# Graph layer with experts: raw rows stored and normalised per block, weights laid out by partition, output rows stored last

## The diff under test

The rows are stored to `z_d` as they are, by ScalarE's queue while the tiles are transposed, in the place of the stores to `out`. Two more columns behind the gates hold each row's scale and bias, and VectorE normalises each fetched block by them. The scaling in place is gone. The stores to `out` go last in SyncE's queue, behind all weights, and the first indirect add waits for them. W1 and W2 are laid out on the host so that a partition's part of an expert is one piece of 8 KB.

```diff
-ZA = 15
...
+ZG = NE + 2
+ZW = C + ZG
...
-        gates = sb("gates", [128, NE * NT])[0:T, :].rearrange("p (t e) -> p t e", t=NT)
+        gates = sb("gates", [128, ZG * NT])[0:T, :].rearrange("p (t e) -> p t e", t=NT)
+        rz, zbias = gates[:, :, NE], gates[:, :, NE + 1]
...
             def load_w2(e):
-                sp.dma_start(W2[:, e, :, :], io["W2"][e].rearrange("(k p) c -> p k c", p=128)).then_inc(w2_in, 16)
+                sp.dma_start(W2[:, e, :, :], io["W2"][e]).then_inc(w2_in, 16)
...
             for e in range(NE):
-                sp.dma_start(W1[:, e, :, :], io["W1"][e].rearrange("(k p) h -> p k h", p=128)).then_inc(w1_in, 16)
+                sp.dma_start(W1[:, e, :, :], io["W1"][e]).then_inc(w1_in, 16)
             load_w2(7)
             sp.wait_ge(n_x, 8)
             load_w2(3)
-
-            z_t = io["z_d"].rearrange("(t p) c -> p t c", p=T)
-            for u in (0, 3, 1, 4, 2):
-                t = 5 * u
-                if t < ZA:
-                    sp.wait_ge(z_put, t + 5)
-                else:
-                    sp.wait_ge(z_put2, t + 5 - ZA)
-                sp.dma_start(z_t[0:112, t:t + 5, 0:C], X[0:112, t:t + 5, :]).then_inc(z_out, 16)
-                sp.dma_start(z_t[112:T, t:t + 5, 0:C], X[112:T, t:t + 5, :]).then_inc(z_out, 16)
-            sp.wait_ge(g_ready, 1)
-            sp.dma_start(z_t[0:112, :, C:ZW], gates[0:112, :, :]).then_inc(g_out, 16)
-            sp.dma_start(z_t[112:T, :, C:ZW], gates[112:T, :, :]).then_inc(g_out, 16)
             sp.wait_ge(n_x, NT)
             for e in range(4, 7):
                 load_w2(e)
+            out_t = io["out"][0:N, :].rearrange("(t p) c -> p t c", p=T)
+            for u in range(5):
+                t = 5 * u
+                sp.dma_start(out_t[0:112, t:t + 5, :], X[0:112, t:t + 5, :]).then_inc(base_out, 16)
+                sp.dma_start(out_t[112:T, t:t + 5, :], X[112:T, t:t + 5, :]).then_inc(base_out, 16)
...
-            pool.wait_ge(z_tr, NT)
-            pool.wait_ge(zb_ready, 1)
-            pool.wait_ge(base_out, 32 * (NT // 5))
-            for t in range(ZA, NT):
-                P.tensor_scalar(X[0:T, t, :], X[0:T, t, :], rz[:, t:t + 1], zbias[:, t:t + 1], ALU.mult, ALU.add).then_inc(z_put2, 1)
             pool.wait_ge(l_idx, 1)
             pool.wait_ge(z_out, 32 * (NT // 5))
             pool.wait_ge(g_out, 32)
...
                 pool.wait_ge(m_y, b + 1)
+                if b == 0:
+                    pool.wait_ge(base_out, 32 * (NT // 5))
                 need(pool, added, 16 * b)
...
             def ex_x(b, s, r):
-                pe.wait_ge(xs_in[s], 16 * (r + 1))
+                need(pe, m_xn, b + 1)
...
+            z_t = io["z_d"].rearrange("(t p) c -> p t c", p=T)
             for t in range(NT):
                 act.wait_ge(z_tr, t + 1)
                 need(act, z_lg, t - 1)
                 nc.scalar.activation(zT[t % 2], ps[:, t % 2, 0:256].rearrange("p (k n) -> p k n", k=2)[:, :, 0:T], ACT.Copy).then_inc(z_T, 1)
                 if t % 5 == 4:
-                    act.dma_start(out_t[0:112, t - 4:t + 1, :], X[0:112, t - 4:t + 1, :]).then_inc(base_out, 16)
-                    act.dma_start(out_t[112:T, t - 4:t + 1, :], X[112:T, t - 4:t + 1, :]).then_inc(base_out, 16)
+                    act.dma_start(z_t[0:112, t - 4:t + 1, 0:C], X[0:112, t - 4:t + 1, :]).then_inc(z_out, 16)
+                    act.dma_start(z_t[112:T, t - 4:t + 1, 0:C], X[112:T, t - 4:t + 1, :]).then_inc(z_out, 16)
...
-            act.wait_ge(zb_ready, 1)
-            act.wait_ge(base_out, 32 * (NT // 5))
-            for t in range(ZA):
-                nc.scalar.activation(X[0:T, t, :], X[0:T, t, :], ACT.Identity, bias=zbias[:, t:t + 1],
-                                     scale=rz[:, t:t + 1]).then_inc(z_put, 1)
             act.wait_ge(row_in, 8)
             nc.scalar.activation(e21, e21, ACT.Exp).then_inc(row_out, 1)
...
                 act.wait_ge(l_hot, g + 1)
                 nc.scalar.activation(owner[g % 2][:, 0:n, 1, :, :], owner[g % 2][:, 0:n, 0, :, :], ACT.Copy, scale=pone[0:T, :]).then_inc(l_own, 1)
+                if g == 0:
+                    act.wait_ge(g_ready, 1)
+                    act.dma_start(z_t[0:112, :, C:ZW], gates[0:112, :, :]).then_inc(g_out, 16)
+                    act.dma_start(z_t[112:T, :, C:ZW], gates[112:T, :, :]).then_inc(g_out, 16)
...
-                V.tensor_copy(wcol[:, s:s + 1], xsb[s][:, C:ZW][:, ds(e, 1)]).then_inc(m_wc, 1)
+                V.tensor_copy(wcol[:, s:s + 1], xsb[s][:, C:C + NE][:, ds(e, 1)]).then_inc(m_wc, 1)
+
+            def normalise(s, r):
+                v.wait_ge(xs_in[s], 16 * (r + 1))
+                V.tensor_scalar(xsb[s][:, 0:C], xsb[s][:, 0:C], xsb[s][:, C + NE:C + NE + 1], xsb[s][:, C + NE + 1:ZW],
+                                ALU.mult, ALU.add).then_inc(m_xn, 1)
+
+            normalise(0, 0)
             v.wait_ge(w1_in, 16 * NE)
             expert_in(0, 0)
+            normalise(1, 0)
 
             def expert_v(b, s, r):
                 if not isinstance(b, int) or b + 1 < TB:
                     expert_in(b + 1, (s + 1) % 4)
-            over(v, TB, 4, expert_v, ahead=1)
+                if not isinstance(b, int) or b + 2 < TB:
+                    normalise((s + 2) % 4, r + (s + 2) // 4)
+            over(v, TB, 4, expert_v, ahead=2)
...
-              np.asarray(L0_ffn_ln_g).T, np.asarray(L0_ffn_ln_b).T, L0_ffn_W1,
-              np.asarray(L0_ffn_b1).reshape(NE, 8, 128).transpose(2, 1, 0), L0_ffn_W2, L0_ffn_b2]
+              np.asarray(L0_ffn_ln_g).T, np.asarray(L0_ffn_ln_b).T, np.asarray(L0_ffn_W1).reshape(NE, 2, 128, H).transpose(0, 2, 1, 3),
+              np.asarray(L0_ffn_b1).reshape(NE, 8, 128).transpose(2, 1, 0), np.asarray(L0_ffn_W2).reshape(NE, 8, 128, C).transpose(0, 2, 1, 3), L0_ffn_b2]
```

More of the change, by code:

```diff
@@ L54 @@
 TB = (2 * N + NE * 127) // 128
-ZW = C + NE
+ZG = NE + 2
+ZW = C + ZG
 LA = [0, 3, 6, 9, 12, 13]
@@ L169, in build @@
         ones3 = cut(64, BF16)
-        (rstd, s1, nrm, sq_h, sq_s, cc_, epsc, zbias, o2, f2, tmpa, tmpb, tmpc, rz, wgt1, wgt2, scl, hbias, rs1,
+        (rstd, s1, nrm, sq_h, sq_s, cc_, epsc, zb_, o2, f2, tmpa, tmpb, tmpc, rz_, wgt1, wgt2, scl, hbias, rs1,
          root) = [cut(NT)[0:T, :] for _ in range(20)]
@@ L271, in build @@
         W1b = [a.rearrange("p (k h) -> p k h", k=2) for a in (D[:, 2 * H:4 * H], ED[:, 0:2 * H])]
-        xsb = [ED[:, 3040 + ZW * s:3040 + ZW * s + ZW] for s in range(4)]
+        xsb = [ED[:, 2880 + ZW * s:2880 + ZW * s + ZW] for s in range(4)]
         cut = cutter(A[:, NE * (2 * H + C // 2):])
@@ L343, in build @@
         tok_slots = sem("token_slots_ready")
-        zb_ready, z_put, z_put2, z_out, g_ready, g_out = sem("z_bias_ready"), sem("z_scaled"), sem("z_scaled_pool"), sem("z_stored"), sem("gates_ready"), sem("gates_stored")
+        z_out, g_ready, g_out = sem("z_stored"), sem("gates_ready"), sem("gates_stored")
         base_out = sem("out_base_stored")
@@ L350, in build @@
         m_w1, dve_go = sem("m_w1"), sem("dve_go")
-        m_wc = sem("m_wc")
+        m_wc, m_xn = sem("m_wc"), sem("m_rows_normalised")
         added = sem("expert_added")
@@ L923, in _ @@
                 select(b)
-            out_t = io["out"][0:N, :].rearrange("(t p) c -> p t c", p=T)
+            z_t = io["z_d"].rearrange("(t p) c -> p t c", p=T)
             for t in range(NT):
@@ L1361, in _ @@
             chain(V.tensor_tensor(rz, rz, rstd, ALU.mult))
-            V.scalar_tensor_tensor(zbias, mean_, -1.0, rz, ALU.mult, ALU.mult).then_inc(zb_ready, 1)
+            chain(V.scalar_tensor_tensor(zbias, mean_, -1.0, rz, ALU.mult, ALU.mult))
             lift = [T, NT, NE]
@@ L1434, in gate_columns @@
                 chain(V.tensor_tensor(t2, oh2, wgt2.unsqueeze(2).to_broadcast(lift), ALU.mult))
-                V.tensor_tensor(gates, t1, t2, ALU.add).then_inc(g_ready, 1)
+                V.tensor_tensor(gates[:, :, 0:NE], t1, t2, ALU.add).then_inc(g_ready, 1)
             def block_experts():
```

## What the kernel has to compute

```python
def reference(x, src, dst, edge_weight, ...):
    xn = _layernorm(x, axis=-1)
    x = x + _L0_gnn_ref(xn, src, dst, edge_weight, ...) + _L0_mix_ref(xn[None], ...)[0]
    x = x + _L0_ffn_ref(_layernorm(x, axis=-1)[None], ...)[0]
    return x

def _L0_ffn_ref(x, Wr, br, ln_g, ln_b, W1, b1, W2, b2):
    logits = xt @ Wr + br
    top_p, top_idx = jax.lax.top_k(softmax(logits), 2)
    weights = top_p / top_p.sum(axis=-1, keepdims=True)
    xn = (xt - mu) * jax.lax.rsqrt(var + LN_EPS)
    xe = xn[None] * ln_g[:, None] + ln_b[:, None]
    h = gelu(einsum('end,edh->enh', xe, W1) + b1[:, None])
    y = einsum('enh,ehd->end', h, W2) + b2[:, None]
    out = (weights[:, :, None] * sel).sum(axis=1)   # sel: y of each row's two experts
```

## Where the time went without the edit

| what | value |
|---|---|
| time, median of 3 runs | 1277.09 us (1275.77 to 1279.1) |
| profiled execution: its time, its span | 1274.23 us, 1272.4 us |
| busy, share of the span | PE 82%, PEld 66%, DVE 57%, POOL 54%, ACT 47% |
| last gather issued | 737.89 us |
| transposes and logits of the 25 tiles | 762 to 792 us |
| ScalarE scales its 15 tiles | 798.27 to 805.75 us |
| stores of `z_d` issued by SyncE | 800.86 to 814.0 us, then three W2 loads |
| fetch of a block from `z_d` to its landing | 2.8 / 2.9 / 6.8 us (least, median, most) |
| first expert product starts | 828.15 us |
| expert stage | 56 blocks, one every 7.65 us, to 1256 us |

### Profiler output for the unedited kernel

One profiled execution on the slowest core, in us unless ns is written; L12 is line 12 of the kernel. 1 busy time (PEld: TensorE's weight loads), 2 busy tenths in 40 slices (PEclk: granted clock), 3 DMA queues, 4 the chain that ended last, 5 costly groups with the idle time before them and its releaser, 6 DMA issues.

```text
span 1272.4 us, 20166 instructions
## 1 busy us (share of the span) xinstructions
PE 1048.7 (82%) x5500; PEld 840.9 (66%) x5501; DVE 723.1 (57%) x1612; ACT 599.3 (47%) x1549; POOL 685.2 (54%) x657
## 2 busy tenths in 40 slices
PE   2499959985787788878877668299999999999996
PEld 1277735552565666656665228189999999999995
DVE  9998756653777777787775757632223232223230
ACT  0144425558767766676674613433333333333331
POOL 3658757777777777777777720313333333333331
PEclk8699969997888888888888555599999999999998
DMA  7012123333333333333333779812222222222221
GB/s 164 7 45 80 34 72 104 103 106 106 104 101 104 104 101 103 104 104 104 100 104 104 120 129 400 234 18 34 33 36 40 34 33 33 33 35 38 37 34 17
DMA packets 65708, 108.04 MB, mean 85 GB/s; under 512 B 16717, under 2 KB 47346, under 8 KB 65634
## 3 DMA queue, kind: packets, MB, share of 16 engines
q0 software_dynamic: 33792, 73.27, 25.2%
q1 hardware_dynamic: 28182, 30.14, 7.7%
q10 hardware_dynamic: 3660, 3.80, 0.9%
HBM read 88.77 MB, written 18.37 MB: 84 GB/s over the span
## 4 chain that ended last, share of the span: by engine, by line
PE 59%; issue 11%; DVE 11%; DMA 8%; POOL 7%; ACT 2%; DVEq 2%; ACTq 0%; POOLq 0%
PE ps L733 16%; PE ps L744 16%; PE ps L604 10%; POOL rec_d L493 6%; DMA arena_c<-y_d,arena_e 5%; PE ps L613 5%; PE ps L651 5%; DVE arena_c L1194 4%; POOL arena_c L503 1%; PE ps L682 1%; PE ps L723 1%; PE ps L689 1%; PE ps L742 1%; PE ps L567 1%; DVE arena_c L1244 1%
## 5 line engine op out<-in xcount | busy, mean ns | idle before, releaser
L503 POOL DMA_INDIRECT arena_c<-y_d,arena_e x440 | 430.2, 978 | 144.9 <-issue 86.8
L604 PE MATMUL ps<-arena_c,arena_e 128*125 128x256 f32 x880 | 282.3, 445 | 120.4 <-DVE arena_c L1194 78.8
L604 PEld LDWEIGHTS ps<-arena_c,arena_e 128*125 128x125 f32 x880 | 168.8, 212 | 211.9 <-issue 121.0
L1194 DVE TENSOR_TENSOR arena_c<-arena_c,ps 125x256 f32 x440 | 183.0, 416 | 121.4 <-PE ps L604 104.8
L825 ACT ACTIVATE arena_e<-arena_e 128x125 f32<-128x125 bf16 x440 | 201.4, 508 | 90.5 <-PE ps L604 73.1
L527 POOL DMA_INDIRECT out<-arena_a,bn x56 | 88.8, 1586 | 282.4 <-ACT arena_a L969 279.4
L958 ACT ACTIVATE arena_d<-ps,small 128x128 f32<-128x128 f32 x448 | 121.6, 382 | 185.0 <-PE ps L733 185.0
L744 PE MATMUL ps<-arena_c,arena_d 128*128 x896 | 208.4, 386 | 0.0
L744 PEld LDWEIGHTS ps<-arena_c,arena_d 128*128 128x128 f32 x896 | 165.6, 190 | 27.0
L1474 DVE TENSOR_SCALAR arena_a<-ps,small 128x128 f32<-128x128 f32 x112 | 40.8, 405 | 214.1 <-PE ps L723 214.1
L733 PEld LDWEIGHTS ps<-arena_a,arena_d 128*128 128x128 f32 x896 | 106.8, 196 | 2.6 <-DVE arena_a L1474 1.2
(11 more groups left out here) (317 smaller groups left out, 1315.5 us busy)
## 6 DMA issues: line engine op xcount, KB each, us to landing
arena_c<-in_W SPq DMA_DIRECT2D x8, 1024.0 KB, 17.4
arena_a<-in_W SPq DMA_DIRECT2D x8, 1024.0 KB, 13.5
arena_c<-y_d,arena_e POOLq DMA_INDIRECT x440, 2.8
x<-in_x SPq DMA_DIRECT2D x5, 560.0 KB
out<-x ACTq DMA_DIRECT2D x5, 560.0 KB
z_d<-x SPq DMA_DIRECT2D x5, 560.0 KB
y_d<-arena_c SPq DMA_DIRECT2D x15, 125.0 KB
y_d<-arena_a SPq DMA_DIRECT2D x10, 125.0 KB
```

The lines of the kernel that those rows point to most:

```text
L503: pool.indirect_dma_start(ring[:, b % GR, :], None, io["y_d"], bass.IndirectOffsetOnAxis(gix[:, b:b + 1], 0)).then_inc(gth[b % GR], 16)
L604: nc.tensor.matmul(pair(b), sel[b % SR], ring[:, b % GR, :], start=True, stop=True).then_inc(g_mm, 1)
L1194: V.tensor_tensor(part, part, pair(b), ALU.add).then_inc(g_acc, 1)
```

## A guess before measuring

It took TensorE to bound the expert stage, and VectorE's routing and the first fetch the stretch ahead. There -1.1 - 3.9 + 1.1 + 0.5 = -3.4 us, with about 2 at the gathers -5.4: 1271.7 us, range 1262 to 1278.

## On the chip

About level: a run takes 0.38% more time than it did.

The change makes the kernel slower by 0.4%: 1280.38 us (median of 28 runs, 1277.01 to 1283.21) against 1275.47 us for the kernel before in the same rounds (28 runs, 1271.54 to 1279.1). The ratio is 1.0038, interval 1.0030 to 1.0047, or 4.9 us. The profiled execution after took 1282.22 us, 8.0 more than the one before; 1.8 of the 8.0 are there before the transposes begin, less than the executions of one kernel differ among themselves.

What follows compares the result with a forecast made beforehand.

Steps and rivals of the forecast that it cites:

- the sum: Ahead of the experts, -1.1 - 3.9 + 1.1 + 0.5 = -3.4 us; with about 2 us at the gathers, -5.4 together.
- Pieces of 8 KB should give back about 2 us at the end of the gathers: Last gather, 20.24 us: W2 loads in 1 KB pieces add to it; 8 KB pieces give back about 2 us, not 17.
- the last gathers are slow because their padding reads one row: End of the gathers: last blocks, mostly padding reading one row of y_d, taken as main cause of the 20.24 us.
- The scaling taken from ScalarE frees 1.1 us only: 790 to 828 us: removing 15 us of store, scaling and second store frees about 1.1, as VectorE's routing runs beside it.
- The first fetch falls by 3.9 us: First fetch, 6.81 us against a median of 2.9: falls by 3.9, last three W2 loads going at 790 us, not 814.
- The normalisation and the copy of W1 behind it cost 1.1: After the first fetch: normalisation about 0.45 us, W1 and small copies about 1.5, partly beside the transposes; about +1.1 us.
- The gates' store on ScalarE costs 0.5: Between two list steps: the gates' store on ScalarE gives back about 0.5 us, entered as +0.5.
- The expert stage stays as it is: Expert stage: TensorE busy without a gap, VectorE 13.88 of 45 us; one more short VectorE operation a block changes nothing.
- The strongest way to the other side: At 809 us weights and output rows still fill queues; ScalarE stands some 6 us issuing gates: 1281 us; slower, chance 0.12.

## Review

### Why the prediction was wrong

It forecast 1271.7 us, 5.4 below, and the kernel became 4.9 us slower, outside the range of 1262 to 1278.

**The main cause: ScalarE stands in issuing DMAs.** In the stage of transposes and router logits ScalarE copies each transposed tile for TensorE and stores five tiles at a time through its own DMA queue. After the change two of these issues take 5.37 and 8.13 us, against 0.90 at most before; ScalarE is idle 13.0 us there, copies no transposed tile meanwhile, TensorE waits 10.4 us for these copies, and the stage takes 41.0 us instead of 29.8. With the stores of rows and gates issued by GpSimd, and all else as in the changed kernel, the stage took 29.8 us and the kernel was 0.53% faster than before (ratio 0.9947, 0.9927 to 0.9967) instead of 0.38% slower. Moving these issues is thus worth about 0.9% (the difference of the two ratios), 11.6 us, and with them moved the rest of the change is a gain.

**Why they take so long.** SyncE's and ScalarE's queues are served packet for packet while both have work: 419 to 418 packets from 780 to 785 us before, 242 to 239 after. The Trainium skill, "DMA: Bandwidth & Descriptors", section "Queues, rings and completion order", says that each DMA engine goes round the queues it has work for, at packet granularity; these counts agree. With weights in pieces of 8 KB beside them, ScalarE's pieces of 1 KB moved 1.04 MB from 780 to 800 us instead of 2.44 MB, and their queue filled up. With the old layout alone put back the two stalls were gone and the stage took 29.8 us; with W1 alone back in pieces of 4 KB the first fell from 5.37 to 1.69 us. The order has its part: with the last three W2 loads and the output rows held back, the second stall fell from 8.13 to 1.55 us. The new layout alone in the old kernel also stalled ScalarE for 5.25 us and cost nothing (0.9989, 0.9977 to 1.0000), since ScalarE waited there for the same stores a little later.

The steps of the prediction, one by one:

- **The step that failed: the sum had no term for the stage of transposes.** It began at 790 us, when that stage was over, and gave no reason for passing over it, though the change puts larger pieces, and more loads and stores, beside the stores that ScalarE issues there. The missing term is +11.2 us (29.8 to 41.0). In the kernel before, the stores of the same sizes at this place took 0.90 us at most to issue, but that holds only for what was queued beside them. A sign stood in the trace of the kernel before, on SyncE's queue, where issuing two W2 loads took 16.59 us:

```profile
767.53 16.59 SPq L400 DMA_DIRECT2D arena_c<-in_W  x2
```

- Pieces of 8 KB should give back about 2 us at the end of the gathers. From the issue of the first W2 load to the last sum it took 50.4 and 48.0 us in the two executions with 1 KB pieces (before, and the old layout put back), and 46.7 to 48.2 in the six with 8 KB. The means differ by 1.8 us, which fits, but the two groups touch. That the last gathers are slow because their padding reads one row was not tried.
- The scaling taken from ScalarE frees 1.1 us only, as VectorE's routing runs beside it. The principle held, the size was low: from the last logits to the first fetch it took 25.5 us instead of 27.8, 2.3 less. 1.1 of it is the wait for the exponential. 0.9 more is VectorE's own work from the two hot masks to the first list, 5.9 us instead of 6.8; before, GpSimd's ten scalings ran beside it. No run was made to test that they slowed VectorE, but the rows point there: one `tensor_tensor` on 125x200 (line 1401) took 0.54 us at 801.74, beside the scalings, which ended at 805.3, and 0.37 us with the new layout alone in the old kernel, where they had ended at 801.5 and it ran at 803.07.
- The first fetch falls by 3.9 us because the last three W2 loads no longer run beside it: right in size, 6.81 to 2.77. The earlier issue alone is enough (2.68 us with the old layout put back into the changed kernel), and so nearly is the new layout alone (3.33 us in the old kernel). The normalisation and the copy of W1 behind it cost 1.1: they cost 1.6 (8.4 us from fetch to product became 6.0, where the fetch alone gives back 4.0).
- The gates' store on ScalarE costs 0.5. In the changed kernel it cost nothing to be seen, as the stretch is no longer than with that store on GpSimd (25.5 and 25.8 us): the first stalls had pushed it behind the output rows, its issue took 2.1 us, and it had landed at 827.2 us, ahead of the list at 830.0. As soon as they were mended it took 7.5 us (old layout) or 5.8 us (rows stored by GpSimd).
- The expert stage stays as it is: right. In 350 us of it TensorE was busy for 350.00 us in both, with VectorE at 121.2 instead of 102.3.
- The strongest way to the other side was that weights and output rows still fill the queues when the gates are stored, ScalarE stands some 6 us in issuing them, and the kernel takes 1281 us. The mechanism was right and the place wrong: it struck 30 us earlier, at the stores of the rows, and cost 11.2 us there, while the gates' store cost nothing. That the kernel then took 1280.4 us, near its 1281, is luck.

From the first transpose to the first product: +11.2 for the stalled stage, -2.3 to the fetch, -2.5 from fetch to product, +6.3 us by the unrounded rows (66.1 to 72.4). With some 1.8 us given back at the gathers (the difference of the means above, an estimate) that makes 4.5, near the measured 4.9.

### What to carry to other kernels

Before a store or load is put on a compute engine's queue, count what is in flight in its window, in pieces too: packets of the queues took turns here, so large pieces on one queue starve small pieces on another, and once the small ones pile up the issuing engine stands still, in the middle of its compute. Put bulk transfers on an engine that has nothing else to do there (here GpSimd, whose issues took under 1 us each for the rows), and when one such stall is mended look for the next DMA issue behind it. A layout with larger pieces is to be timed together with the order of the transfers beside it: alone it cost nothing here (0.9989), with the new order it cost 0.3% (1.0038 against 1.0008).

### What the runs showed of the hardware that was not expected

The issue of one DMA of 65 KB held ScalarE for up to 8.13 us, while the same instruction took 0.5 us a few tiles earlier. The Trainium skill, "DMA: Bandwidth & Descriptors", section "Issuing engines are not separate DMA queues", has it that DMAs issued from several engines at once save only the sequencer's time to start them, "which is usually small relative to the DMA itself". Here that time was the whole loss.

The stalls end at about the same backlog. It is an estimate, bytes issued ahead of the DMA less bytes moved, all in pieces of 1 KB. In the changed kernel the issues of 5.37 and 8.13 us began with 1.43 and 1.58 MB in ScalarE's queue, and both ended when 1.18 MB were left. Over all runs eleven issues of ScalarE's row stores took more than 1.4 us, and ten of them ended at 1.0 to 1.2 MB, that is 1,000 to 1,200 pieces (the eleventh, the fifth store of the changed kernel, at 0.66). Where a stall begins is less sharp. In the kernel before, 1.19 MB at the third store (three issues of 0.573 MB and two of 0.067, less 0.66 moved by 779.0 us) and 1.33 MB at the fourth cost 0.52 and 0.90 us, but with W1 alone in the old layout an issue at 1.26 MB took 4.19 us.

The backlog seems to count in pieces, not in bytes. After the change SyncE issued its five W2 loads of 1 MB in 0.33 to 0.49 us each. The second part of its first store to `out`, 65 pieces, then stood for 7.46 us, with an estimated 6.8 MB of weights in 8 KB pieces and 560 pieces of rows ahead of it (13 loads of 1.05 MB less 6.86 moved by 781.1 us), that is 7.3 MB but some 1,390 pieces, about as many as ScalarE's 1.43 MB held. It ended with some 1,050 left.

With the old layout put back into the changed kernel SyncE's issues of five W2 loads took 30.68 us from 765.5 us on, and ScalarE's in that time 0.32 to 0.92 us each: a full queue held up its own issuer and not the other.
